# Five extra TensorE filler calls at the head of a TTT + SwiGLU kernel

**Trace summary.** The page is one execution under the profiler, slowest core; times in us unless marked ns, Lnnn a source line. Parts: engine busy times, 40 slices in busy tenths (PEclk is TensorE's granted clock), DMA queues, the critical chain, the costliest instruction groups (busy, mean ns, idle before and its releaser), DMA issues.

```text
span 125.7 us, 3639 instructions
## 1 busy us (share of the span) xinstructions
PE 118.2 (94%) x1058; PEld 116.2 (92%) x1058; DVE 95.8 (76%) x391; ACT 99.3 (79%) x434; POOL 72.8 (58%) x131
## 2 busy tenths in 40 slices
PE   6949999999999999999999999999999999999960
PEld 6739999999999999999999999999999999988950
DVE  1687999999889978867787767777587685977840
ACT  0577899999999898797998885968687797897740
POOL 5369676846999945885559056432344443464260
PEclk9995999999999999999999999999999999999999
DMA  1465333200000100001010011010110101011112
GB/s 34 126 185 167 108 103 101 85 0 8 0 3 0 41 6 22 22 5 42 6 36 8 11 31 40 9 29 13 39 29 21 34 8 47 6 41 28 31 44 64
DMA packets 10241, 5.12 MB, mean 41 GB/s; under 512 B 880, under 2 KB 10224, under 8 KB 10224
## 3 DMA queue, kind: packets, MB, share of 16 engines
q1 hardware_dynamic: 9240, 4.59, 13.1%
q10 hardware_dynamic: 984, 0.33, 1.1%
HBM read 2.82 MB, written 2.10 MB: 39 GB/s over the span
## 4 chain that ended last, share of the span: by engine, by line
PE 86%; DMA 3%; ACTq 2%; DVE 2%; ACT 2%; issue 1%; POOL 1%; POOLq 0%
PE ps_down L1358 15%; PE ps_ffn L1341 9%; PE ps_ffn L1343 8%; PE ps_tgn L1375 6%; PE ps_y L1303 6%; PE ps_chain L1311 5%; PE ps_y L1315 5%; PE ps_pq L1413 5%; PE ps_tgn L1382 5%; PE ps_pq L1391 4%; PE ps_pq L1398 3%; DMA b_col<-L_attn_bkv_dram 3%; PE ps_pq L1405 3%; PE ps_tgn L1369 3%; PE ps_ffn L1426 2%; ACTq L573 1%
## 5 line engine op out<-in xcount | busy, mean ns | idle before, releaser
L341 POOL TENSOR_TENSOR rstd<-meansq,neg_half 128x2 f32<-128x2 f32 (+1 forms) x52 | 35.5, 686 | 39.4 <-ACT squares L474 38.8
L1358 PE MATMUL ps_down<-downT,h 128*128 128x128 f32 x174 | 24.1, 277 | 0.0
L1358 PEld LDWEIGHTS ps_down<-downT,h 128*128 128x128 f32 x174 | 21.6, 192 | 0.6 <-DVE h L881 0.4
L881 DVE SCALAR_TENSOR_TENSOR h<-ps_ffn,silu 128x256 f32<-128x256 f32 x45 | 18.1, 415 | 2.8 <-ACT silu L479 2.5
L479 ACT ACTIVATE silu<-ps_ffn 128x256 f32<-128x256 f32 x45 | 17.2, 385 | 3.1 <-PE ps_ffn L1343 2.2
L1341 PE MATMUL ps_ffn<-x3hi,gateT 128*128 128x256 f32 x45 | 15.8, 351 | 0.2 <-DVE h L881 0.2
L347 POOL TENSOR_TENSOR rstd<-var,neg_half 128x2 f32<-128x2 f32 (+1 forms) x17 | 12.4, 728 | 4.8 <-DVE var L901 4.8
L876 DVE SCALAR_TENSOR_TENSOR UT<-ps_chain,neg_c,UT 128x128 f32<-128x128 f32 x31 | 10.8, 348 | 5.2 <-PE ps_chain L1311 4.8
L357 POOL TENSOR_SCALAR xs<-xn 128x256 f32<-128x256 f32 (+1 forms) x17 | 14.3, 849 | 0.2 <-DVE xn L914 0.2
L500 ACT ACTIVATE xn<-X,shift,rstd 128x128 f32<-128x128 f32 x30 | 13.1, 489 | 0.5 <-POOL shift L352 0.5
L474 ACT ACTIVATE squares<-X,neg_mean 128x129 f32<-128x129 f32 x32 | 12.7, 407 | 0.9 <-DVE X L951 0.8
(11 more groups left out here) (156 smaller groups left out, 352.9 us busy)
## 6 DMA issues: line engine op xcount, KB each, us to landing
X<-L_attn_x_dram SPq DMA_DIRECT2D x31, 64.0 KB
out_dram<-X SPq DMA_DIRECT2D x30, 64.0 KB
gate_i<-L_ffn_w_gate_dram SPq DMA_DIRECT2D x1, 192.0 KB, 3.1
up_i<-L_ffn_w_up_dram SPq DMA_DIRECT2D x1, 192.0 KB, 3.6
down_i<-L_ffn_w_down_dram SPq DMA_DIRECT2D x1, 192.0 KB, 3.6
out_dram<-X ACTq DMA_DIRECT2D x2, 64.0 KB
X<-L_attn_x_dram ACTq DMA_DIRECT2D x1, 64.0 KB
w_rows<-L_attn_W_dram ACTq DMA_DIRECT2D x1, 64.0 KB, 2.6
```

The source lines that it names most:

```text
L341: g.tensor_tensor(rstd[i][:, cols], meansq[i][:, cols], neg_half[:, js], ALU.pow).then_inc(rstd_done[i], 1)
L881: v.scalar_tensor_tensor(out=h[ffn_buffer(c)][t][:], in0=tile_bank(c, t)[:, GC:2 * GC, :], scalar=QSCALE * QSCALE * SQRT_D, in1=silu[ffn_b ...
L1358: last = mm(down_rows(c, j), h[ffn_buffer(c)][t][:, j, :], downT[:, t, :], start=(t == 0), stop=(t == HT - 1))
```

**Starting point.**

| | before |
|---|---|
| median of 3 executions | 127.78 us (127.05 to 128.31) |
| the profiled execution, its time | 127.69 us |
| the profiled execution, its span | 125.7 us |
| TensorE matmul busy | 118.2 us, 94% of the span |
| TensorE weight load busy | 116.2 us, 92% |
| ScalarE, VectorE, GpSimd busy | 99.3, 95.8, 72.8 us |
| share of TensorE in the chain that ended last | 86% |
| mean granted TensorE clock | 0.985 of full speed |

**Computes.**

```python
def reference(x, W0, Wkv, bkv, eta, w_gate, w_up, w_down):   # x: (16, 256, 128) f32
    x = x + layernorm(ttt(layernorm(x), W0, Wkv, bkv, eta))
    x = x + layernorm(ffn(layernorm(x), w_gate, w_up, w_down))
    return x

def ttt(x, W0, Wkv, bkv, eta):                    # b, s, d = x.shape
    v = einsum('bsd,ed->bse', x, Wkv[d:]) + bkv[d:]
    def step(W, inp):                             # one token of the 16 sequences
        xt, vt = inp
        y = xt @ W.T
        gW = 2.0 / (b * d) * ((y - vt).T @ xt)
        return W - eta * gW, y
    return swapaxes(scan(step, W0, (swapaxes(x, 0, 1), swapaxes(v, 0, 1)))[1], 0, 1)

def ffn(x, w_gate, w_up, w_down):                 # int32 weights, HIDDEN = 384
    gate, up = x @ (w_gate / 127).T, x @ (w_up / 127).T
    return (silu(gate) * up) @ (w_down / 127).T
```

**Change tried.** One more filler call ahead of the first transposition (11 for 10), one between the first and the second transposition, two between the first and the second gram, and one behind the second gram. Each call is one matmul of `warm` by `warm` and waits for nothing. No other instruction is changed or moved.

```diff
             pe.wait_ge(consts, 1)
-            keep_warm(10)
+            keep_warm(11)
             x_transposed(0)
+            keep_warm(1)
             x_transposed(1)
             gram(0)
+            keep_warm(2)
             gram(1)
+            keep_warm(1)
             setup(0)
             n_squared(0)
             setup(1)
```

**Outcome.** New time over old: 0.9875, so faster.

| | before | after |
|---|---|---|
| median | 127.93 us (127.05 to 128.31, 6 executions) | 126.28 us (126.13 to 126.43, 6 executions) |
| ratio, 95% interval | | 0.9875 (0.9842 to 0.9909) |
| the profiled execution: time, span | 127.69, 125.7 us | 126.31, 124.6 us |
| third squaring of N starts (unit 2, the first with two chunks) | 13.63 us | 12.53 us |
| from there to the end of the span | 112.07 us | 112.07 us |

The change makes the kernel 1.25% faster, and its times lie within 0.3 us where those of before spread over 1.26 us.

A forecast was written before the change was run, and what follows sets the result against it. The prediction took TensorE to bound the kernel and summed 127.78 - 1.0 (clock held early) + 0.15 (call ahead of setup) to about 126.9 us, within 126.0 and 128.1.

The forecast's parts named there:

- That the clock would hold: Early stretch behind TensorE's idle waits: the fall to 0.50, about 3.4 us, is gone; chance about two in three.
- That one call fits into the first wait and two into the second, and delay nothing: TensorE's waits of 0.52 and 0.95 us: fillers of at most 0.46 us each fit, one and two, without delay.
- the eleventh opening call would run up to 0.20 us over: Opening burst: the eleventh call overruns its 0.26 us wait by up to 0.20 us, absorbed by the second transposition's wait.
- That 1.0 us of the possible 1.7 would come back: The 3.4 us at half speed would need 1.7 us; estimated 1.0 us returns, as TensorE waits for GpSimd and ScalarE tiles.
- the two engines that the prediction named: GpSimd, 0.86 to 1.00 busy in the first three half-speed windows, and ScalarE, 0.99 in two; TensorE waits for their tiles.
- That the gain would reach the end: Later part of the kernel: TensorE is the bound there as well, so most of the 1.0 us reaches the end.
- That the last call, ahead of the setup matmuls, would cost 0.15 us: The call behind the second gram, directly ahead of setup: costs up to 0.46 us, estimated 0.15.
- That the sum may start from the median: Starting point of the sum for the whole kernel: 127.78 us, from which the 1.0 us saving was taken.
- The price it named for the other side: Early stretch still too idle with four short fillers: clock falls as before, calls ahead of setup add 0.15 to 0.46 us, 128.1 us.

**Why the time came out lower than predicted.**

The main cause of the 1.65 us is TensorE's clock in the first 14 us; 1.1 us of it stands in the two traces. In the kernel before, TensorE waited up to 0.95 us for data between the transpositions and grams, and then ran 3.4 us at 1.2 GHz, a granted clock of 0.50. With the filler calls it ran at 2.4 GHz there, and the third squaring of N (the first of a unit with two chunks) started at 12.53 us instead of 13.63; from that point to the end of the span both kernels took 112.07 us. With the four calls in and behind the gaps alone the kernel took 126.32 us, as with the whole change (126.28). With the added opening call alone, an execution in which the clock happened to hold took 126.34 us with both gaps open, while six others, with a mean clock of 0.982 to 0.986, took 127.04 to 127.48 us. So it is the clock that pays, not the filled gap.

The prediction forecast 126.9 us, and held a gain of over 1% for less likely (0.33) than one within 1% (0.60); the gain was 1.25%.

**That the clock would hold**: right, as far as the trace (1.00 from 9 to 13 us) and the times of all six executions of the changed kernel (126.13 to 126.43 us) show. The prediction gave it two chances in three.

**That one call fits into the first wait and two into the second, and delay nothing**: right; 0.30 and 0.19 us of the 0.52 and 0.95 us were left as waits, and the second gram started at 8.21 us for 8.30. That the eleventh opening call would run up to 0.20 us over did not show: its burst ended at 5.92 us, and the first transposition waited another 0.25 us for its data, which came later in this execution.

**That 1.0 us of the possible 1.7 would come back**: right for the profiled execution, 1.1 us. Most of the rest went into a new wait: at full speed the chain of waits runs through ScalarE's copy of `XT` for 0.46 us behind a transposition, TensorE's weight loads stand idle for it (0.3 us) and for ScalarE's `xn` (0.2 us), and TensorE is 0.82 busy between 10 and 11 us. Of the two engines that the prediction named, ScalarE was waited for; no wait for GpSimd shows in that stretch.

**That the gain would reach the end**: right, and in full, as the constant 112 us behind the third squaring show. In that part TensorE is busy almost without a break (107.2 of the 107.5 us from 12.53 to 120 us).

**That the last call, ahead of the setup matmuls, would cost 0.15 us**: wrong. Without it the kernel took 126.28 us, the same; the setup starts at 8.84 us with it and at 8.86 us without. The setup matmul needs ScalarE's `w_rows`, on which ScalarE works for 0.69 us from 8.29 us on, and the call runs in the shadow of that work.

**That the sum may start from the median**: the step that failed. The term was 127.78 - 1.0, but the saving of 1.0 us was read from one execution, 127.69 us, and taken off a median over executions of different kinds. Seventeen further executions of the kernel before split into eight at 127.02 to 127.56 us, with a mean clock of 0.982 to 0.986 like the profiled one (0.985), and nine at 127.92 to 128.38 us. The eight have a median of 127.30 us, 1.02 us above the changed kernel: from that start the saving of 1.0 us was right. So of the 0.65 us by which the sum came out too high, 0.15 is the price of the last call and nearly all the rest the starting point, 127.78 for 127.30 (an estimate from these numbers). What the second kind is was made visible with eight opening calls instead of ten and no gap calls: an execution of 128.06 us, in which TensorE ran at half speed from the start to past 12 us and the third squaring started at 14.26 us, 1.73 us later than in the changed kernel. If the slower executions of before are of that kind, which fits their times but was not seen in a trace of that kernel, the change gives back about 1.0 us in about half of the executions and 1.6 to 2.1 us in the others. With the added opening call alone none of ten executions was as slow as those nine, which fits a clock that comes up late behind too short a burst. The prediction saw the spread of 1.26 us and widened its range by it, but had no term for it.

The price it named for the other side, 128.1 us with the clock fallen, was too high: with the gap calls on 8 columns instead of 128, an execution in which the clock did fall took 127.28 us, within the 127.02 to 127.56 us of the kernel before with the clock fallen. No price of fillers that don't hold the clock shows there.

What stays open: why one execution keeps its clock and the next one of the same kernel doesn't. On a second chip, of nineteen executions of the kernel before, five took 126.12 to 126.31 us without any added call, seven 127.01 to 127.34 us and seven 128.02 to 128.85 us; so the size of the gain depends on the run and the chip, and an execution that keeps its clock has nothing to gain. The changed kernel was not timed on that chip. Nor is the opening call free of merit: alone it lowered the median to 127.15 us (ratio 0.9939, 0.9902 to 0.9977). The full effect of the gap calls was seen only behind ten or eleven opening calls: behind eight, the same four calls left the median at 127.18 us, with nine executions from 126.22 to 127.41 us, where eight opening calls alone gave 126.88 to 128.57 us.

**What to carry to other kernels.**

Where TensorE is the bound, try matmuls that nobody reads in its short waits near the start: at full clock they cost nothing here in the shadow of a wait, and half the clock cost 1.1 us (3.4 us of it) to 1.7 us (from the start to past 12 us), which nothing later recovered. Look at all executions and not at the median alone: here two or three bunches of times, each tight in itself, meant that the clock went another way from one execution to the next, and a profile showed one of them only. A saving read from one profiled execution belongs to its bunch and is not to be taken off a median over several. Check the clock by the duration of equal matmuls, not by the recorded clock alone.

**What the hardware showed that was not expected.**

In every trace of this case the recorded clock reads 1.00 from the start of the span until its first change, though the first filler records take 421 ns or more. Two stretches of the opening burst, 4.5 to 5 us, the same instruction (mean duration behind the busy time); the kernel before:

```profile
L1276 PE MATMUL ps_chain<-warm 128*128 128x128 f32 x4 | 1.1, 421 | 0.0
```

and the kernel with the opening call alone:

```profile
L1276 PE MATMUL ps_chain<-warm 128*128 128x128 f32 x6 | 0.8, 275 | 0.0
```

421 ns against 275 ns, with 1.00 recorded in both. The same two durations stand under a recorded change: the records of a transposition of this shape at 10.34 us in the kernel before, where the clock is recorded as 0.50, took

```profile
L1369 PE MATMUL ps_tgn<-ident,xn 128*128 128x128 f32 x2 | 0.6, 421 | 0.0
```

and matmuls of this shape later on, at 1.00, a median of 275 ns (L1303). So the first is 1.2 GHz, the second 2.4 GHz. The burst of the kernel before stays at 421 ns to its end, and the next matmul of full speed is the transposition at 5.95 us; with the opening call alone the rise came between 4.0 and 4.5 us, though both bursts began at 1.05 us. The same eleven calls took 4.23 us there and 4.87 us in the changed kernel. The Trainium skill, page "TensorE: Matmul & The Clock Gate", Part 1, says that the default state is throttled and activity releases it, and that the number of matmuls run cold varies from run to run of one kernel; the traces agree, with 421 ns at the start of each and a rise at different moments. The same part ("Seeing it yourself") warns that the recorded clock events can't be fully trusted; the 421 ns under a recorded 1.00 fit that warning.

The clock fell although no wait was longer than 0.95 us: in the kernel before TensorE was idle for 0.26, 0.52 and 0.95 us between 5.7 and 8.3 us, and at 9.3 us the clock went to 0.50 while TensorE was busy again without a break. No single wait decided it: with the opening call alone the profiled execution had waits of 0.65, 0.52 and 0.90 us in the same places, with the gap calls alone one of 1.09 us ahead of the first transposition, and in both the clock stayed at 1.00 there.
